# Graph attention: mask and maxima added by VectorE in 6 of 16 steps, their relu on GpSimd, and fillers in three waits of TensorE

### What does this kernel compute?

```python
h = jnp.maximum(_layernorm(x, axis=-1), 0.0)
Wh = jnp.einsum('bnf,fo->bno', h, W)
src = Wh @ a[:F_out, 0]
dst = Wh @ a[F_out:, 0]
e = jax.nn.leaky_relu(src[:, :, None] + dst[:, None, :], negative_slope=0.2)
scores = jnp.where(adj > 0, e, jnp.float32(NEG_BIG))
attention = jax.nn.softmax(scores, axis=2)
h_prime = jnp.einsum('bij,bjo->bio', attention, Wh)
x = x + jax.nn.relu(h_prime)      # the first GAT: elu, and a node mask
```

### What does the change do?

In steps 5, 7, 9, 11, 13 and 15 of each GAT ("row steps") TensorE issues no mask product and no `less_rows`. It writes the negative maxima once per half to a bank of their own. VectorE adds mask, column term and that bank into `gw_sum` one step ahead (`masked_row`), and then adds the relu from `gy` (a tensor_tensor, all in SBUF). GpSimd makes the relu of these steps in place of ScalarE. The other ten steps are as before, over other banks. Fillers: 13 before the first gates of the graph network, 7 before the transposes ahead of the attention's projections, and two before each of the last three row products ahead of its first step, with 3 in place of 6 after them.

```diff
+ROW_STEPS = (5, 7, 9, 11, 13, 15)
+BANK_STEPS = tuple(u for u in range(STEPS) if u not in ROW_STEPS)
-WARM_START, WARM_TOPS, WARM_SCORES, WARM_NORM, WARM_HALF = 21, 8, 6, 20, 10
+WARM_START, WARM_FOLD, WARM_QKV, WARM_TOPS, WARM_AHEAD, WARM_SCORES, WARM_NORM, WARM_HALF = 21, 13, 7, 8, 2, 3, 20, 10
+        gw_sum = k_rows[:, 2:4, :].bitcast(F32)
...
         def score_bank(u):
-            return (4, 7)[u % 2] if u < T else (4, 7, 5, 6)[u % 4]
+            n = BANK_STEPS.index(u)
+            return (4, 7)[n % 2] if u < T else (4, 7, 6)[n % 3]
+        def last_in_bank(u):
+            return max((m for m in BANK_STEPS if m < u and score_bank(m) == score_bank(u)), default=None)
+        def less_top_bank(k, half):
+            return (wh_banks[k][2], f2_bank[0])[half]
...
+            def row_relus(k):
+                pool.wait_ge(S["f1_ready"], 2 * (k + 1))
+                pool.wait_ge(S["fcol_saved"], WH_BANKS * (k + 1))
+                for u in ROW_STEPS:
+                    if u >= YBUFS:
+                        pool.wait_ge(S["gprob_ready"], k * STEPS + u - YBUFS + 1)
+                    pool.tensor_scalar(gy[:, u % YBUFS, :], f1row[:, halves[u // T]], fcol[:, u % T, 1:2], 0.0, ALU.add, ALU.max
+                                       ).then_inc(S["rowrelu_ready"], 1)
+            row_relus(0)
             deviations(0, 1)
+            row_relus(1)
...
                 def exponent(u):
                     y = gy[:, u % YBUFS, :]
+                    if u in ROW_STEPS:
+                        dve.wait_ge(S["wsum_ready"], k * len(ROW_STEPS) + ROW_STEPS.index(u) + 1)
+                        dve.wait_ge(S["rowrelu_ready"], k * len(ROW_STEPS) + ROW_STEPS.index(u) + 1)
+                        v.tensor_tensor(y, gw_sum[:, ROW_STEPS.index(u) % 2, :], y, ALU.add).then_inc(S["arg_ready"], 1)
+                        return
...
+                def masked_row(u):
+                    half, t = u // T, u % T
+                    dve.wait_ge(S["lesstop_psum"], 2 * k + half + 1)
+                    if u in ROW_STEPS[2:]:
+                        dve.wait_ge(S["arg_ready"], k * STEPS + u - 3)
+                    v.scalar_tensor_tensor(out=gw_sum[:, ROW_STEPS.index(u) % 2, :], in0=noedge_t[:, t, halves[half]],
+                                           scalar=fcol[:, t, 2:3], in1=psum[:, less_top_bank(k, half), :],
+                                           op0=ALU.add, op1=ALU.add).then_inc(S["wsum_ready"], 1)
...
                 for u in range(STEPS):
+                    if u + 1 in ROW_STEPS:
+                        masked_row(u + 1)
                     exponent(u)
...
-                    if u + RELUS_AHEAD < STEPS:
+                    if u + RELUS_AHEAD in BANK_STEPS:
                         relu(u + RELUS_AHEAD)
...
                 if l == 0:
+                    keep_warm(WARM_FOLD, 2, qp[:, 0, :])
                     pe.wait_ge(wfold_ready, LAYERS)
...
             lone_rows(1)
+            keep_warm(WARM_QKV, 2)
             turn_out(1)
...
             value_sums()
-            next_rows(AHEAD)
+            next_rows(ROW_BANKS)
             pe.wait_ge(S["vsum_saved"], 1)
+            for _ in range(AHEAD - ROW_BANKS):
+                keep_warm(WARM_AHEAD, 7)
+                next_rows(1)
             keep_warm(WARM_SCORES, 7)
...
                     less_rows(b, top_row[:, halves[half]]).then_inc(S["gscore_ready"], 1)
+                    if u in (1, T):
+                        if half:
+                            pe.wait_ge(S["rowmax_done"], (k + 1) * T)
+                        mm(psum[:, less_top_bank(k, half), :], minus_s[:], top_row[:, halves[half]], start=True, stop=True
+                           ).then_inc(S["lesstop_psum"], 1)
...
                     while issued < min(STEPS, u + (3 if u + 2 < T else 5)):
-                        gat_scores(issued)
+                        if issued in BANK_STEPS:
+                            gat_scores(issued)
                         issued += 1
...
                     pe.wait_ge(S["gprob_ready"], k * STEPS + u + 1)
+                    if u == T:
+                        pe.wait_ge(S["wsum_ready"], k * len(ROW_STEPS) + sum(m < T for m in ROW_STEPS))
```

More of the change, by code:

```diff
@@ L218, in build @@
                  "wh_psum wh_ready f2_ready f1_psum f1_ready fcol_saved alone_ready alone_psum alone_saved "
-                 "small less_one top_ready top_psum toprow_ready gscore_ready relu_ready arg_ready gprob_ready "
+                 "small less_one top_ready top_psum toprow_ready lesstop_psum wsum_ready rowrelu_ready gscore_ready relu_ready arg_ready gprob_ready "
                  "gpv_step gout_ready elu_out result_ready mask_in divided ctx_in rcp_ready spread_ready last_divided wo_ready gfold_ready").split()
@@ L664, in exponent @@
                 def exponent(u):
-                    dve.wait_ge(S["gscore_ready"], k * STEPS + u + 1)
-                    dve.wait_ge(S["relu_ready"], k * STEPS + u + 1)
                     y = gy[:, u % YBUFS, :]
+                    if u in ROW_STEPS:
[3 more added lines that the diff above has]
+                        return
+                    dve.wait_ge(S["gscore_ready"], k * len(BANK_STEPS) + BANK_STEPS.index(u) + 1)
+                    dve.wait_ge(S["relu_ready"], k * len(BANK_STEPS) + BANK_STEPS.index(u) + 1)
                     v.scalar_tensor_tensor(out=y, in0=psum[:, score_bank(u), :], scalar=fcol[:, u % T, 2:3], in1=y,
                                            op0=ALU.add, op1=ALU.add).then_inc(S["arg_ready"], 1)
+                def masked_row(u):
[6 more added lines that the diff above has]
+                                           op0=ALU.add, op1=ALU.add).then_inc(S["wsum_ready"], 1)
                 def epilogue_steps(half):
@@ L1333, in gat_scores @@
                     half, t = u // T, u % T
-                    if u >= T + 4:
-                        pe.wait_ge(S["arg_ready"], k * STEPS + u - 3)
-                    elif u >= T + 2:
+                    b, before = score_bank(u), last_in_bank(u)
+                    if before is not None:
+                        pe.wait_ge(S["arg_ready"], k * STEPS + before + 1)
+                    elif b in f2_bank:
                         pe.wait_ge(S["rowmax_done"], (k + 1) * T)
-                    elif u >= 2:
-                        pe.wait_ge(S["arg_ready"], k * STEPS + u - 1)
-                    b = score_bank(u)
                     mm(psum[:, b, :], identb_s[:], noedge_t[:, t, halves[half]], start=True, stop=False, skip_group_check=True)
```

### What does the profiler show before the change?

How to read it: one execution, slowest core, us unless ns; L and a number is a source line. 1 busy time by engine, 2 the same in 40 slices (tenths; PEclk the granted TensorE clock), 3 DMA queues, 4 the chain that set the end, 5 groups by cost and what they waited for, 6 DMA issues and landing times.

```text
span 323.0 us, 4719 instructions; the slowest of 8 cores (315.3 to 323.0 us)
## 1 busy us (share of the span) xinstructions
PE 301.1 (93%) x1630; PEld 123.6 (38%) x1636; DVE 220.0 (68%) x593; ACT 175.3 (54%) x306; POOL 50.6 (16%) x43
## 2 busy tenths in 40 slices
PE   8499899998899899999999999999999999989994
PEld 3244344344342111222222222221835567445674
DVE  2963756437578765888888897960657957778762
ACT  1404515243555322878888887876116785167770
POOL 4603947912200100000000000000060001100000
PEclk9979999999799755999999999999999999999999
DMA  6998016060004100000000000010000000000010
GB/s 171 319 316 226 39 30 230 0 132 3 1 0 121 29 0 1 2 2 3 0 5 0 2 1 3 17 25 11 0 2 0 0 2 1 0 0 2 0 36 32
DMA packets 5861, 14.23 MB, mean 44 GB/s; under 512 B 1087, under 2 KB 2370, under 8 KB 5838
## 3 DMA queue, kind: packets, MB, share of 16 engines
q1 hardware_dynamic: 5838, 13.93, 15.0%
HBM read 10.73 MB, written 0.52 MB: 35 GB/s over the span
## 4 chain that ended last, share of the span: by engine, by line
PE 66%; DVE 16%; issue 7%; ACT 4%; DMA 4%; SPq 1%; POOL 1%; DVEq 0%
PE banks L1052 9%; PE banks L1150 9%; PE banks L1381 7%; PE banks L1122 7%; PE banks L979 6%; PE banks L934 3%; PE banks L968 3%; DMA q_rows<-maxrow 3%; DVE h_parts L559 2%; PE banks L1288 2%; PE banks L1129 2%; DVE work L670 2%; PE banks L1291 2%; DVE xn L466 2%; PE banks L989 2%
## 5 line engine op out<-in xcount | busy, mean ns | idle before, releaser
L851 ACT ACTIVATE work<-banks,shrink 128x512 f32<-128x512 f32 x128 | 79.1, 687 | 35.6 <-PE banks L1129 35.3
L559 DVE CUSTOM_DVE_ANT_0 h_parts<-banks,noedge 128x512 bf16<-128x512 f32 x128 | 81.7, 688 | 19.8 <-PE banks L1052 18.3
L1052 PE MATMUL banks<-k_rows,q_rows 48*128 48x512 f16 x128 | 45.4, 415 | 2.3 <-DVE rowmax L559 2.1
L1129 PE MATMUL banks<-q_rows,k_rows 50*128 50x512 f16 x128 | 43.5, 400 | 0.0
L1150 PE MATMUL banks<-work,vp 128*32 128x512 f32 x256 | 40.9, 626 | 0.4 <-ACT work L851 0.4
L357 POOL TENSOR_TENSOR rstd<-var,minus_half 128x4 f32<-128x4 f32 x8 | 8.0, 1016 | 173.8 <-DVE var L460 173.8
L1381 PE MATMUL banks<-wh,work 128*128 128x129 f32 x256 | 35.0, 285 | 0.0
L382 POOL TENSOR_SCALAR noedge_t<-stage 128x1024 bf16<-128x1024 int32 x8 | 29.5, 3684 | 22.7 <-DMA stage<-in_adj_t 22.2
L1381 PEld LDWEIGHTS banks<-wh,work 128*128 128x128 f32 x256 | 30.4, 191 | 5.3 <-issue 3.6
L670 DVE SCALAR_TENSOR_TENSOR work<-banks,fcol,work 128x512 f32<-128x512 f32 x32 | 23.3, 748 | 10.3 <-PE banks L1288 10.3
L1122 PE MATMUL banks<-noedge_t,identb_s 64*64 64x512 bf16 x128 | 27.9, 432 | 0.3
(11 more groups left out here) (191 smaller groups left out, 382.4 us busy)
## 6 DMA issues: line engine op xcount, KB each, us to landing
stage<-in_adj SPq DMA_DIRECT2D x8, 512.0 KB, 12.2
stage<-in_adj_t SPq DMA_DIRECT2D x8, 512.0 KB, 6.9
crossed<-noedge_t SPq DMA_DIRECT2D x2, 512.0 KB, 6.0
late_s<-in_late_pack SPq DMA_DIRECT2D x1, 995.5 KB, 17.1
gru_s<-in_gru_pack SPq DMA_DIRECT2D x1, 643.0 KB, 7.6
q_rows<-qp SPq DMA_DIRECT2D x6, 96.0 KB, 3.3
k_rows<-kp SPq DMA_DIRECT2D x6, 96.0 KB, 3.4
xs<-in_x SPq DMA_DIRECT2D x1, 512.0 KB, 4.4
```

The costliest lines, as they stand in the source:

```text
L559: v.tensor_tensor_reduce(junk[:, n % 2, 0:HALF], psum[:, bank, :], noedge[:, t, halves[h]], 1.0, LOWEST, ALU.add, ALU.max, rowmax[:, h, hp ...
L851: a.activation(work[:, n % PROBS, :], psum[:, score_at(n), :], ACT.Exp, scale=shrink[:]).then_inc(S["prob_ready"], 1)
L1052: return mm(psum[:, slot_bank(slot_at[use]), :], q_rows[rows, hp, t * P:(t + 1) * P], k_rows[rows, hp, halves[h]], start=True, stop=True)
L1129: mm(psum[:, score_at(n), :], k_rows[rows, hp, kt * P:(kt + 1) * P], q_rows[rows, hp, halves[half]], start=False, stop=True, skip_group_ch ...
```

### What were the times without the change?

| | |
|---|---|
| time, median of 3 | 325.43 us (323.94 to 325.97) |
| the profiled execution | 324.58 us, span of its slowest core 323.0 us |
| spans of cores 0 to 7 | 315.8, 317.7, 323.0, 320.9, 316.4, 316.3, 315.3, 316.6 us |
| their mean granted clocks | 0.981, 0.981, 0.958, 0.957, 0.987, 0.980, 0.987, 0.984 |
| busy share of the slowest core | PE 93%, DVE 68%, ACT 54%, POOL 16% |
| last 40 products of a GAT, by the chain | 4.66 us from 271.33, 4.68 us from 313.76 |
| first exponent of VectorE in the first GAT, end of its last | 250.17, 272.23 us |
| waits of PE that get fillers | 3.88 us before 16.00; 1.59 us before 83.70; about 0.2 to 0.6 us before the row products from 106.14 |

### What did the forecast say?

TensorE was taken to set the pace in the GATs, and the low clock to cost time ahead of them: 325.4 - 4.2 (GATs) - 1.2 - 0.8 - 2 (fillers) = 317.2, stated as 317.5 us, range 312.5 to 323.

### Faster or slower?

The edit saved 3.2% of the run time.

The kernel after took 315.11 us (median, 314.56 to 316.07) against 324.98 us: a ratio of 0.9678, 95% interval 0.9629 to 0.9726, or 9.9 us less. The forecast was 317.5 us. The profiled execution took 315.55 us, with spans of cores 0 to 7 of 310.3, 309.7, 311.0, 311.5, 311.5, 309.7, 309.4 and 313.8 us and mean clocks of 0.998, 0.999, 0.998, 0.987, 0.993, 0.999, 0.997 and 0.989. In the runs further down, a clock fall on single cores makes many executions count as disturbed and be left out of the ratios, so the medians of all executions stand beside those.

What follows compares the result with a forecast made beforehand.

Steps and rivals of the forecast that it cites:

- The first two fillers: Ahead of the first gates and of the projections: a higher TensorE clock there saves 1.2 and 0.8 us.
- The fillers in the attention: In short waits ahead of the low-clock stretch: they prevent its loss of about 5 us one time in two, 2 us.
- The graph attentions: GAT product loops: TensorE paces, VectorE ends nearly together; 1.3 us saved in the first, 2.9 in the second.
- GpSimd: In the GATs' row steps: at about 1.5 us a relu it keeps up.
- The other side: In the GATs, relus and VectorE's SBUF passes slow each other, each GAT grows 2 us: 329 us; slower given 0.04.

### Why the time was in the forecast range, and which terms of it were wrong

**The main cause.** The kernel became faster because TensorE no longer falls to the lower of its two clock levels (a granted clock of 0.50, 1.2 GHz) ahead of the GATs. With the added fillers alone it took 315.29 us, with everything 315.11 us, with the new graph attention alone 324.33 us, and before 324.98 and 325.99 us on the two chips. The largest part is the multi-head attention: before, two cores of eight ran for about 20 us at 0.50 (106.6 to 127.1 and 108.5 to 129.1 us) and took 116.0 us for a stage that the others did in 109.3 to 109.8, and the slowest core is the time. After, all eight took 109.2 or 109.3. The Trainium skill, "TensorE: Matmul & The Clock Gate", section "What's actually happening", says that the throttled clock is the default and that activity releases it; the trace agrees in that fillers in three waits lifted the clock of 14 to 20 us from 0.72 to 1.00 and removed the long fall in the attention. The two part where, before the change, the low clock held for about 20 us with TensorE shown as busy for 6.00 of 6.00 us; there the measurement decides.

**The first two fillers** were put at 1.2 and 0.8 us. On the slowest cores the stage up to the first aggregation lost 1.6 us and the next, with the projections, 1.2. The eight gate products behind the first wait took 3.70 us on core 7 for 5.40 on core 2 before, where 3.44 was taken for the full rate. The mechanism was right, the size a little low.

**The fillers in the attention** were put at 2 us, a fall of 5 us prevented one time in two. This term was mis-sized, by far the most: the long fall cost the slowest core 6.8 us, and no core had it in the profiled execution of the whole change, of all fillers alone, or of these fillers alone (319.78 us against 325.99). Short falls of 3.5 us still came, on two cores with all fillers alone, and cost them 1.0 to 1.3 us. With the two earlier groups alone one core's mean clock was 0.968 in two of four runs (320.12 and 321.67 us against 316.58 and 316.90), and the trace of one of these has the long fall. So it is the products laid between the last row products that settle it.

**The graph attentions** were put at 4.2 us, 1.3 in the first and 2.9 in the second, on the ground that TensorE set the pace and VectorE would end nearly together with it. This is the step that failed. In the first GAT nothing was gained: from its first value product to the first filler ahead of the next, 27.7 us before and after, on the cores that kept their clock. VectorE ends its last exponent 22.2 us after its first began, against 22.1 before, and the next layer's statistics wait for it. In these 22 us VectorE was busy for 17.8 before and 21.2 after. TensorE's value products did get done sooner, in 22.3 us from first to last for 24.1, and TensorE waited for the rest. With VectorE's second pass cut from 512 elements to 4, its result left unused and one wait moved to fit, the stretch fell to 25.7 us, the second GAT's products from 21.8 to 21.1 and the time to 310.77 us. So VectorE's two passes a row step, 0.66 and 0.61 us each from start to start, paid out what TensorE saved. In the second GAT no statistics follow, and the value products took 21.8 us for 24.1, but the start of that GAT grew by 0.6 us, as two of VectorE's small operations beside GpSimd's relus took 0.64 us longer. With all relus on ScalarE that came back (the time was 313.05 us, its ratio not clearly apart from the whole change's). A core with an undisturbed clock gains 1.7 us in both GATs.

**Even that does not reach the time**, and the forecast had no term for it. The new waits of TensorE in the GATs, 0.71 and 0.53 us in steps 4 and 5, are followed on some cores by a clock fall, on others not: in the first GAT on core 3, in the second on core 7. A third core, 4, fell between the GATs. In the profiled execution core 7 had 0.78 from 291 to 295 us and 0.50 from 295 to 299, its second GAT's products took 24.7 us in place of 21.8, and it was the slowest core by 2.3 us. With the old GAT and all fillers, all cores took 24.1 and none fell in or between the GATs. With all relus on ScalarE the second wait was 0.29 us, with the second pass cut there was none, and in neither profiled execution did a core fall inside the steps of a GAT, though with all relus on ScalarE six fell between the GATs; with the new graph attention alone, and the same two waits, one core of eight fell inside. That fits these waits as the cause, but no run fills them alone, so it is not shown. The Trainium skill, "TensorE: Matmul & The Clock Gate", section "A second HAM failure mode: psum-queue depth-cycling", describes short idle times between groups of products that make the clock swing; core 7 agrees in kind, with idle times of 0.71 and 0.53 us between its value products ahead of the fall at 293.2 us.

**GpSimd** was said to keep up at about 1.5 us a relu. Its relu took 1.99 us and it did keep up in the loop, but it was not free. The other side, 329 us by GpSimd and VectorE slowing each other, did not come: VectorE's passes of 512 elements stayed at 0.68 to 0.75 us.

So the total, 2.4 us under the forecast, is a sum of two errors: a gain ahead of the GATs of 10.2 us on the slowest core for 4 forecast, and a loss in them of 1.2 us there for a gain of 4.2. That 6.2 us too little and 5.4 us too much nearly cancel is luck: the time fell in the range though both large terms were wrong.

What stays open is why, with the same program, the clock falls on one core and not on its neighbour. No run here separates that from when in the stage each core comes to its waits. Open as well is whether the new graph attention adds anything to the time: the kernel with all fillers and the old one took 315.29 us where the kernel before took 325.99, and was not measured beside the whole change (315.11 for 324.98).

### What carries over to other kernels?

On several cores the time is the slowest core's, so compare the cores by stage first: a stage that takes 116 us on two cores and 109.3 to 109.8 on six, with a granted clock of 0.50 on the two, names the clock as the cause, and a few products nobody reads in waits of half a microsecond can be worth more than a rebuilt inner loop. Before work is moved off the engine that sets the pace, add up the receiving engine's passes from its first to the last thing that the next stage needs, not per step: here VectorE had slack in every pair of steps and none over the sixteen. And look at the clock behind every wait that such a move opens on TensorE: here it fell in each GAT on one core of eight, and those two cores gave back all of the 1.7 us that the undisturbed ones gained.

### What was not expected of the hardware?

- Waits of TensorE of only 0.58, 0.23 and 0.23 us between row products stood ahead of stretches of about 20 us at 0.50 of the clock on two cores before the change, and of 3.5 us on a third; the same waits on core 0, before the change and with the two earlier groups of fillers alone, were followed by no fall there.
- A low stretch of TensorE lasted 20 us while the engine showed as fully busy (6.00 of 6.00 us) in it.
- Some VectorE operations on 4 elements went from 0.18 and 0.17 us to 0.37 and 0.62 beside a GpSimd pass over SBUF, while most beside the same pass kept their 0.15 to 0.18, and VectorE passes of 512 elements grew by at most 0.07.
- GpSimd's relu with two operations took 1.99 us on 128x512, its subtraction with one 1.49.
